# Time-major B products in five of eight states instead of four: a selective-scan kernel on one Trainium2 core

## What was changed

Bodies are taken in pairs. In the first of a pair n = 1 and 3 are turned, as before; in the second n = 1, 2 and 3, so only n = 0 is multiplied on VectorE. The scaled values go round three buffers instead of two. In the second body TensorE forms the new batch, t = 1, after unit() and ahead of accumulate(gb, 0), and ScalarE scales it at s = 3 and 4. A pair loads three spread rows of B instead of four.

```diff
-TURNED, PLAINS = (1, 3), (0, 2)
-PLAIN, TURNS = len(PLAINS), len(TURNED)
+TURNED, PLAINS = ((1, 3), (1, 2, 3)), ((0, 2), (0,))
+PLAIN, TURNS = sum(map(len, PLAINS)), sum(map(len, TURNED))
+SCALED = 3
...
-        scaled = sb("scaled", [128, TURNS, TC, DI])
+        scaled = sb("scaled", [128, SCALED, TC, DI])
...
+        def plain(odd, nn):
+
+            return odd * len(PLAINS[0]) + PLAINS[odd].index(nn)
+
+        def turned_at(odd, t):
+
+            return odd * len(TURNED[0]) + t
...
-                    def turn_scaled(gb, t, d):
-
-                        s = TURNED[t] * DT + d
+                    def turn_scaled(gb, gp, odd, t, d):
+
+                        s = TURNED[odd][t] * DT + d
+                        u = turned_at(odd, t)
                         pe.wait_ge(scan_done, gb * STEPS + s + 1)
                         for c in range(TC):
                             if d == 0:
-                                pe.wait_ge(scaled_ready, (gb * TURNS + t) * TC + c + 1)
-                            mm = pe.matmul(ps[:, A0 + s % FREE_A, c * 128:(c + 1) * 128], scaled[:, t, c, d * 128:(d + 1) * 128],
+                                pe.wait_ge(scaled_ready, (gp * TURNS + u) * TC + c + 1)
+                            mm = pe.matmul(ps[:, A0 + s % FREE_A, c * 128:(c + 1) * 128], scaled[:, u % SCALED, c, d * 128:(d + 1) * 128],
                                            ident, is_transpose=True, start=c == 0, stop=c == TC - 1, skip_group_check=True)
                         mm.then_inc(b_turned, 1)
...
+                        if odd:
+                            for d in range(DT):
+                                turn_scaled(gb, gp, odd, 1, d)
                         if first:
                             pe.wait_ge(y_evac, ONE + it * (KH * DT) + kh * DT)
                         accumulate(gb, 0, start=first)
                         for d in range(DT):
-                            turn_scaled(gb, 1, d)
+                            turn_scaled(gb, gp, odd, len(TURNED[odd]) - 1, d)
                         accumulate(gb, 1)
...
-                    def scale_turned(kh, i, gb, t, c):
+                    def scale_turned(kh, i, gp, t, c):

                         k, j = stage(kh)[:2]
-                        act.wait_ge(b_turned, FREE_T + (gb * TURNS + t) * DT - (TURNS - 1) * DT)
+                        odd = i % 2
+                        u = turned_at(odd, t)
+                        back = SCALED if u >= SCALED else TURNS - (TURNS - 1 - u) // SCALED * SCALED
+                        act.wait_ge(b_turned, FREE_T + (gp * TURNS + u + 1 - back) * DT)
                         act.wait_ge(bt_ready, KP * (it + 1))
                         act.wait_ge(turn_ready, it * BODIES_L + kh * BODIES + c + 1)
-                        nc.scalar.activation(scaled[:, t, c, :], du_turned(kh)[:, c, :], ACT.Copy,
-                                             scale=bt[:, bass.ds(((k * NH + j) * TC + c) * N + i * BODY + TURNED[t], 1)])\
+                        nc.scalar.activation(scaled[:, u % SCALED, c, :], du_turned(kh)[:, c, :], ACT.Copy,
+                                             scale=bt[:, bass.ds(((k * NH + j) * TC + c) * N + i * BODY + TURNED[odd][t], 1)])\
                             .then_inc(scaled_ready, 1)
...
-                            if s // DT in TURNED:
-                                act.wait_ge(scan_done, gs - FREE_A + 1)
+                            if s // DT in TURNED[odd]:
+                                act.wait_ge(scan_done, gs + 1 if s // DT - 1 in TURNED[odd] else gs - FREE_A + 1)
                                 to = a_side[:, s % SLOTS_T, :]
...
                             if s < 3:
                                 for c in ((0, 1), (2,), (3,))[s]:
-                                    scale_turned(kh, i, gb, 0, c)
-                            if s == 2:
-                                copy_b(1, gb)
+                                    scale_turned(kh, i, gp, 0, c)
+                            if s == 2 and not odd:
+                                copy_b(1, gp)
                             elif s == 8 and not (last and kh + 1 == KH):
-                                copy_b(0, gb + 1)
+                                copy_b(0 if odd else 2, gp + odd)
+                            if odd and 3 <= s < 5:
+                                scale_turned(kh, i, gp, 1, 2 * s - 6)
+                                scale_turned(kh, i, gp, 1, 2 * s - 5)
                             if 5 <= s < 5 + TC:
-                                scale_turned(kh, i, gb, 1, s - 5)
+                                scale_turned(kh, i, gp, len(TURNED[odd]) - 1, s - 5)
...
+                                if kh + 1 < KH:
+                                    positive_and_log()
+                                times_b(0)
+                                for nn in range(BODY):
+                                    scan(nn, 0)
+                                    scan(nn, 1)
+                                    if nn + 1 in PLAINS[odd]:
+                                        times_b(nn + 1)
+                                    scan(nn, 2)
```

More of the change, by code:

```diff
@@ L253, in _ @@
                         k, j = stage(kh)[:2]
-                        with sp.Fori(0, BODIES) as i:
-                            gb = it * BODIES_L + kh * BODIES + i
+                        with sp.Fori(0, BODIES // 2) as pair:
+                            gp = it * (BODIES_L // 2) + kh * (BODIES // 2) + pair
                             def row(n):
                                 return rows_bc[k, bass.ds(n, 1), j * HALF:(j + 1) * HALF].to_broadcast([128, HALF])
[L261 to L264, removed]
+                            for odd in range(2):
+                                for m in range(BODY):
+                                    n = (pair * 2 + odd) * BODY + m
+                                    if m in PLAINS[odd]:
+                                        p = plain(odd, m)
+                                        sp.wait_ge(b_ready, gp * PLAIN + p + 1)
+                                        sp.sem_inc(space_seen, 1)
+                                        sp.dma_start(brep[:, p, :], row(n)).then_inc(b_copied[p], 16)
+                                    sp.wait_ge(hc_done, (gp * 2 + odd) * BODY + m + 1)
                                     sp.sem_inc(space_seen, 1)
[L266 to L269, removed]
+                                    sp.dma_start(crep[:, m, :], row(N + n)).then_inc(c_copied[m], 16)
                 sp.wait_ge(y_evac, ONE + (b + 1) * (depth * KH * DT))
@@ L394, in scan_body @@
                         gu = it * US + kh * BODIES + i
+                        gp, odd = it * (BODIES_L // 2) + kh * (BODIES // 2) + i // 2, i % 2
                         follows = not first or kh > 0
@@ L407, in scan_body @@
                         for d in range(DT):
-                            turn_scaled(gb, 0, d)
+                            turn_scaled(gb, gp, odd, 0, d)
                         if follows:
@@ L620, in keep_turn, with copy_b @@
                                              ps[:, bank, 0:DI], ACT.Copy).then_inc(turn_ready, 1)
-                    def copy_b(p, gb):
-                        act.wait_ge(b_copied[p], 16 * (gb + 1))
-                        act.wait_ge(mult_done, gb * PLAIN + p + 1)
+                    def copy_b(p, gp):
+                        act.wait_ge(b_copied[p], 16 * (gp + 1))
+                        act.wait_ge(mult_done, gp * PLAIN + p + 1)
                         nc.scalar.activation(ps[:, BB, :], brep[:, p, :], ACT.Copy).then_inc(b_ready, 1)
-                    def scale_turned(kh, i, gb, t, c):
+                    def scale_turned(kh, i, gp, t, c):
                         k, j = stage(kh)[:2]
-                        act.wait_ge(b_turned, FREE_T + (gb * TURNS + t) * DT - (TURNS - 1) * DT)
+                        odd = i % 2
+                        u = turned_at(odd, t)
+                        back = SCALED if u >= SCALED else TURNS - (TURNS - 1 - u) // SCALED * SCALED
+                        act.wait_ge(b_turned, FREE_T + (gp * TURNS + u + 1 - back) * DT)
                         act.wait_ge(bt_ready, KP * (it + 1))
                         act.wait_ge(turn_ready, it * BODIES_L + kh * BODIES + c + 1)
-                        nc.scalar.activation(scaled[:, t, c, :], du_turned(kh)[:, c, :], ACT.Copy,
-                                             scale=bt[:, bass.ds(((k * NH + j) * TC + c) * N + i * BODY + TURNED[t], 1)])\
+                        nc.scalar.activation(scaled[:, u % SCALED, c, :], du_turned(kh)[:, c, :], ACT.Copy,
+                                             scale=bt[:, bass.ds(((k * NH + j) * TC + c) * N + i * BODY + TURNED[odd][t], 1)])\
                             .then_inc(scaled_ready, 1)
@@ L681, in _ @@
                     act.wait_ge(v_sum, it * DT + 1)
-                    copy_b(0, it * BODIES_L)
+                    copy_b(0, it * (BODIES_L // 2))
```

(37 more changed lines are left out.)

## The computation

```python
delta = softplus(einsum('bkrl,kdr->bkdl', dts, dt_w) + dt_b)
A = -exp(A_logs)
h = exp(d_t[..., None] * A) * h + (d_t * u_t)[..., None] * B_t[:, :, None, :]
y_t = einsum('bkdn,bkn->bkd', h, C_t)
```

## Baseline

| | |
|---|---|
| median of 3 runs | 28227.9 us |
| the profiled execution's own time | 28305.69 us |
| its span | 28303.8 us |
| mean granted TensorE clock | 0.933 |
| TensorE (PE) busy | 24389.1 us, 86% |
| VectorE (DVE) busy | 23150.0 us, 82% |
| ScalarE (ACT) busy | 19980.7 us, 71% |
| GpSimd (POOL) busy | 19280.5 us, 68% |
| chain that ended last | PE 28%, DVE 22%, issue 22%, POOL 13%, ACT 11% |

### Profiler output for the unedited kernel

How to read it: one execution, slowest core, us unless ns; L and a number is a source line. 1 busy time by engine, 2 the same in 40 slices (tenths; PEclk the granted TensorE clock), 3 DMA queues, 4 the chain that set the end, 5 groups by cost and what they waited for, 6 DMA issues and landing times.

```text
span 28303.8 us, 379548 instructions
## 1 busy us (share of the span) xinstructions
PE 24389.1 (86%) x77112; PEld 11777.3 (42%) x77112; DVE 23150.0 (82%) x20304; ACT 19980.7 (71%) x34928; POOL 19280.5 (68%) x9940
## 2 busy tenths in 40 slices
PE   8888888888888888888888888888888888888888
PEld 4444444444444444444444444444444444444444
DVE  8888888888888888888888888888888888888888
ACT  7777676766777666666777776767767777666766
POOL 7666666666766666666776666666667666666666
PEclk9999999999999999999999999999999999999999
DMA  2222222222222222222222222222222222222222
GB/s 81 69 69 69 69 70 69 70 69 66 81 71 69 69 69 69 69 70 69 66 81 70 69 69 69 70 69 70 69 65 82 70 69 70 69 69 70 69 69 65
DMA packets 1021206, 1983.30 MB, mean 70 GB/s; under 512 B 114832, under 2 KB 114960, under 8 KB 1014032
## 3 DMA queue, kind: packets, MB, share of 16 engines
q1 hardware_dynamic: 1019408, 1962.36, 22.9%
HBM read 1939.88 MB, written 22.02 MB: 69 GB/s over the span
## 4 chain that ended last, share of the span: by engine, by line
PE 28%; DVE 22%; issue 22%; POOL 13%; ACT 11%; DVEq 1%; POOLq 1%; ACTq 0%; DMA 0%; SPq 0%
PE ps L389 13%; DVE hb L863 11%; POOL hb L1044 10%; PE ps L305 8%; DVE hb L843 5%; DVE y L808 4%; PE ps L382 3%; ACT scaled L634 3%; POOL work L1010 2%; ACT a_side L663 2%; ACT y L612 2%; ACT ps L663 1%; PE ps L295 1%; PE ps L337 1%; PE ps L289 1%
## 5 line engine op out<-in xcount | busy, mean ns | idle before, releaser
L1044 POOL TENSOR_TENSOR hb<-hb,crep 128x1536 f32<-128x1536 f32 x4608 | 15892.4, 3454 | 1677.0 <-DVE hb L863 1474.3
L389 PE MATMUL ps<-hb,cst 128*128 128x512 f32 x27648 | 13749.6, 636 | 1869.8 <-POOL hb L1044 1408.9
L389 PEld LDWEIGHTS ps<-hb,cst 128*128 128x128 f32 x27648 | 5166.2, 200 | 7453.0 <-issue 5453.2
L663 ACT ACTIVATE ps<-work,a_neg 128x512 f32<-128x512 f32 x6912 | 4726.5, 684 | 3389.1 <-DVE hb L863 3325.8
L634 ACT ACTIVATE scaled<-xnr,bt 128x384 f32<-128x384 f32 x9216 | 5474.8, 606 | 0.0
L1040 POOL COPY carry<-hb 128x3 f32 x2304 | 437.6, 190 | 6938.3 <-DVE hb L863 6933.2
L663 ACT ACTIVATE a_side<-work,a_neg 128x512 f32<-128x512 f32 x6912 | 4848.9, 714 | 0.0
L863 DVE TENSOR_TENSOR_SCAN hb<-a_side,carry,ps 128x512 f32<-128x512 f32 x3456 | 4214.0, 1261 | 682.7 <-PE ps L382 675.4
L382 PE MATMUL ps<-cst,scaled 128*128 128x128 f32 x27648 | 4038.5, 283 | 784.9 <-DVE hb L863 698.7
L863 DVE TENSOR_TENSOR_SCAN hb<-a_side,ps 128x512 f32<-128x512 f32 x3456 | 4013.0, 1203 | 822.7 <-PE ps L382 785.2
L382 PEld LDWEIGHTS ps<-cst,scaled 128*128 128x128 f32 x27648 | 3225.7, 144 | 2753.6 <-issue 1246.2
(11 more groups left out here) (118 smaller groups left out, 18169.0 us busy)
## 6 DMA issues: line engine op xcount, KB each, us to landing
crep<-rows_bc SPq DMA_DIRECT2D x4608, 256.0 KB, 3.2
brep<-rows_bc SPq DMA_DIRECT2D x2304, 256.0 KB, 3.3
wout<-w_out SPq DMA_DIRECT2D x36, 1641.0 KB, 7.1
wscan<-w_scan SPq DMA_DIRECT2D x36, 870.0 KB, 4.5
win<-w_in SPq DMA_DIRECT2D x36, 785.0 KB, 4.9
rows_bc<-xd SPq DMA_DIRECT2D x144, 128.0 KB, 2.0
x<-x_in SPq DMA_DIRECT2D x4, 768.0 KB, 5.7
out<-x SPq DMA_DIRECT2D x4, 768.0 KB, 4.4
```

The lines of the kernel that those rows point to most:

```text
L389: mm = pe.matmul(ps[:, Y0 + d, :], ident, hb[:, m, d, :], start=start, stop=stop)
L663: nc.scalar.activation(to, delta(kh)[:, s % DT, :], ACT.Exp, scale=a_neg[:, bass.ds(k * N * DT + i * STEPS + s, 1)]).then_inc(exp_done, 1)
L1044: pool.tensor_tensor(hb[:, nn, :, :], hb[:, nn, :, :], spread_c(crep, nn), ALU.mult)\
```

## Expected

The prediction took TensorE as the new bound in carry pairs and GpSimd's pace without the carry; 288 pairs of each kind, 288 x 0.6 = 173 us (0.6%), led to 28,060 us expected, range 27,860 to 28,300 us.

## On the chip

New time over old: 0.9909, so faster.

| | before | after |
|---|---|---|
| median | 28221.25 us (4 runs, 28211.42 to 28266.55) | 27971.12 us (4 runs, 27965.74 to 27975.06) |
| span of the profiled run | 28303.8 us | 27972.1 us |
| mean granted TensorE clock | 0.933 | 0.943 |

The ratio is 0.9909 with a 95% interval of 0.9896 to 0.9921: 250 us faster. The profiled run of before was some 80 us longer than its median, so the two traces lie further apart (332 us) than the medians.

The account below looks back on a forecast made before the run.

Parts of the forecast that it names:

- the bound moves to TensorE instead of falling: Carry pairs: VectorE would need 34.2 us, but TensorE 35.7 us of the 36.2 us, after 973 us of added transposes overall.
- a carry pair gains about 0.5 us: Two bodies starting from the carry: TensorE's 34.0 + 1.7 = 35.7 us against 36.2 us leaves about 0.5 us gained.
- was to give some more: Fourth body of a half: one accumulation of y less gives some more gain; no separate size stated.
- The way to the other side that I had named: Second bodies: in-order new transposes delay the last batch, about 0.5 us a pair, 290 us, giving 28,515 us; slower 0.21.
- the first body of each half stays as it is: First bodies, where the clock falls to 0.85 and VectorE waits for accumulation and store, were to stay unchanged.
- a pair without the carry gains 0.1 us: Pairs of bodies without the carry: GpSimd keeps its pace, so 0.1 us a pair is gained.

## Afterwards

### Why the prediction was right in its range and wrong in its steps

The kernel got 250 us faster, 0.9%; I had said 168 us, with a range that holds 27971.12 us. The direction held, and so did the reason for a small gain: the bound moves to TensorE instead of falling. Where the gain arises did not. That the sum came near is in part luck, as misses of either sign offset each other.

**The main cause.** VectorE gives up 576 multiplies, 1,000 us, but three engines are nearly full, and the same products cost TensorE 12 more transposes in every second body. With a multiply of the same size left in place and all else changed, the kernel took 28399.84 us, 0.39% over before; without it 27971.12 us. So the multiplies are worth 370 to 430 us and the added work takes back some 110 us. The transposes hold back part of the rest: with nine of the twelve left out the kernel took 27626.02 us, 345 us less by the medians and 400 us by the ratios, about half of the 750 us that did not arrive. The rest was not separated. In the second to fourth bodies of zero stages (those that start from zero), where the cut transposes changed the sum by only 0.14 us, GpSimd's pace is the likely bound: it was busy 17.34 us of 18.23 us in a third body before, and 18.13 us of 18.67 us in a fourth body after.

Whole stages, which hold the first bodies too, show where the time went (means in us over 36 layers; stage 7 is the last of a layer and is taken to the end of its last scan):

| stage | before | after | multiply kept | nine transposes cut |
|---|---|---|---|---|
| zero, four a layer | 76.00 | 75.41 | 76.52 | 74.69 |
| carry (1, 3, 5) | 76.97 | 76.14 | 77.15 | 74.55 |
| stage 7 | 77.05 | 73.28 | 77.44 | 71.99 |

Of the 332 us between the two traces, zero stages give 4 x 36 x 0.59 = 85 us, carry stages 3 x 36 x 0.83 = 90 us, and stage 7 alone 36 x 3.77 = 136 us; the last 21 us lie outside the scan. A pair of bodies gained 0.30 us without the carry and 0.41 us with it in stages 1, 3 and 5, against 0.1 and 0.5 us forecast, but not in the bodies that I had named; and stage 7, for which I had no term of its own, gained 1.9 us a pair.

**The step that a carry pair gains about 0.5 us, as its busy times add up: wrong.** I added busy times, 34.0 + 1.7 = 35.7 us of TensorE against 36.2 us. The second and fourth bodies took 18.35 us after 18.11 and 18.13 before. A third and a fourth body together took 36.46 us, 0.2 us more than before. The fourth body, which has one matmul for y less and was to give some more, took as long as the second. The sum leaves out that TensorE's row starts anew with GpSimd's product, in each body, and that VectorE's last three scans (3.6 us) stand behind the third batch. VectorE was busy 16.50 us of such a body of 18.35 us, where it had been busy 17.95 us of 18.10 us: it had 1.45 us less to do and waited 1.70 us more. When the new batch was put ahead of unit(), TensorE's matmuls for the next stage, VectorE's waits for the batches went from 1.37 and 0.27 us to 0.35 and 1.32 us, and the time stayed (27982.74 us). With nine transposes fewer such a body took 17.65 us: the length of TensorE's row is what holds it. The way to the other side that I had named, TensorE in order holding back the last batch, is what happened here, at 0.2 us a pair instead of 0.5. In stage 7, where TensorE has no unit() and none of the next stage's transposes, the second body fell from 17.64 to 16.87 us: there a body that lost a multiply did get shorter.

**The step that the first body of each half stays as it is: wrong.** First bodies of carry stages fell from 22.60 to 21.33 us, in stage 7 from 24.03 to 21.81 us: 3 x 1.27 + 2.22 = 6.0 us a layer, 217 us in 36. First bodies of zero stages got 0.59 us longer, which takes back 4 x 36 x 0.59 = 85 us. Timelines of TensorE in the first body of one carry stage, before and then after (24.87 and 22.63 us long, both above the mean):

```profile
4989.93 4.54 PE L389 MATMUL ps<-hb,cst 128*128 128x512 f32 x6 [2.27 <-POOL hb L1044]
...
5001.59 5.48 PE L389 MATMUL ps<-hb,cst 128*128 128x512 f32 x6 [2.37 <-ACT y L612]
```

```profile
4920.05 4.50 PE L401 MATMUL ps<-hb,cst 128*128 128x512 f32 x6 [1.38 <-POOL hb L1069]
...
4931.71 4.33 PE L401 MATMUL ps<-hb,cst 128*128 128x512 f32 x6 [2.38 <-ACT y L628]
```

TensorE waited 2.27 us for GpSimd's product of the stage before, now 1.38 us, and the accumulation behind the store of y took 5.48 us, now 4.33 us (2.74 us at full clock). GpSimd enters the new stage less late. That is not all gain: the fourth body before and the first one after such a border trade time. With the multiply kept the first carry bodies fell too, to 21.79 us, while the fourth zero bodies rose to 19.36 us. So the two are best taken together: a fourth zero body and the first carry body behind it took 41.44 us before, 40.11 us after, 41.55 us with the multiply kept. It is the time that VectorE gives up that gains 1.3 us there (4 x 36 x 1.33 = 192 us). At the three borders from carry to zero it is 38.47 us before and 39.51 us after, 39.83 us with the multiply kept and 37.98 us with nine transposes cut: there TensorE's added work costs more than the multiply brings. How the gain splits between an earlier product and a faster clock no run separates.

**The step that a pair without the carry gains 0.1 us, as GpSimd keeps its pace: too small.** The second to fourth bodies of zero stages fell from 55.37 to 54.19 us together, 4 x 36 x 1.18 = 170 us, of which the longer first bodies took back 85 us. (The fourth body stands in this sum and in that of the border above, so the two don't add up.) With the multiply kept they took 55.18 us, so its removal brings 1.0 us of it. Timelines of GpSimd, before, in the third and the fourth body of a zero stage:

```profile
5116.67 0.19 POOL L1040 COPY carry<-hb 128x3 f32 x1 [0.34 <-DVE hb L863]
...
5134.90 0.19 POOL L1040 COPY carry<-hb 128x3 f32 x1 [0.35 <-DVE hb L863]
```

and after, in the third and the fourth body:

```profile
5046.28 0.19 POOL L1065 COPY carry<-hb 128x3 f32 x1 [0.35 <-DVE hb L888]
...
5064.09 0.20 POOL L1065 COPY carry<-hb 128x3 f32 x1
```

VectorE's multiply for n = 2 stood between the second and the third scan of n = 1, and GpSimd, which is busy 17.34 us of 18.23 us there, waited for the third. Without the multiply, in the fourth body, it doesn't. Over all 144 zero stages this wait of GpSimd in the second to fourth bodies came to 1.92 us a stage before, 0.40 us after and 1.55 us with the multiply kept: its removal saves GpSimd 1.15 us of waiting, against 1.0 us of time. The two are close; no run took this wait away by itself.

**Half clock.** I had left the clock out of the middle of the stages. Of the 828 bodies that are not first in a stage and not last in a layer, 75 had a mean granted clock below 0.95 before, all in zero stages, and 15 after. Such a body of before (a zero stage's third) took 20.0 us instead of 18.2. TensorE's timeline shows why:

```profile
4798.73 4.54 PE L389 MATMUL ps<-hb,cst 128*128 128x512 f32 x6 [1.90 <-POOL hb L1044]
...
4804.42 2.74 PE L389 MATMUL ps<-hb,cst 128*128 128x512 f32 x6
```

After a wait of 1.90 us for GpSimd one accumulation runs at 4.54 us, with a mean granted clock of 0.61, the next again at 2.74 us, with 1.00. If each of the 60 that are gone had cost those 1.8 us, that would be 108 us of the profiled runs' gain, an upper estimate from one body, and it overlaps the terms above. The count alone does not give the time, though: with the new batch ahead of unit() there were 55 such bodies, 40 more than in the changed kernel, and it took only 12 us longer, since what the fourth zero bodies lost (19.14 us after 18.65) the first carry bodies behind them mostly gave back (20.74 us after 21.33). The Trainium skill, TensorE: Matmul & The Clock Gate, What's actually happening, says that TensorE idles at 1.2 GHz and activity brings 2.4 GHz; the rows agree, 5.48 us at a granted clock of 0.50 in the first body above against 2.74 us at 1.00 for the same six records. But more work on TensorE is not what brought the time: with the multiply kept it did all of it, at a clock of 0.937 and with 51 such bodies, and lost.

### What to carry to other kernels

When work moves from one nearly full engine to another, the sum of busy times is not the bound: follow the second engine's program order from the result that releases it each round to the instruction that the first one waits for, and see whether the moved work lies on that stretch. Then price every kind of stage by itself, its first body included: here the last stage of each layer, one in eight, gave 136 of 332 us. TensorE and GpSimd prepare no next stage there, which is the likely reason. Bodies on both sides of a border trade time, so read them together. A run that keeps the removed instruction and one that cuts the added ones give both prices at once.

### What the runs showed of the hardware

- TensorE was busy 17.20 us of the 18.35 us of the fourth carry body, and weight loads 9.31 us, 51%. The Trainium skill, Perfetto Trace Analysis, Identifying the Most-Contended Engine, would judge TensorE's headroom by MFU (the matmul arithmetic done, as a share of the peak) and the weight loads' busy share rather than by the matmuls' busy share. In this stretch of f32 matmuls the timeline shows TensorE without a gap for 15.8 us, and nine transposes fewer brought 0.71 us: here the matmuls' own row was a better guide than the weight loads' share. MFU was not worked out.
- The three batches of 12 transposes in that body took 1.77, 1.53 and 1.47 us; I had priced one at 1.69 us, from the kernel before. At the shortest, 576 x 1.47 = 847 us. The busy time of all these transposes rose by 703 us, from 4038.5 to 4741.9 us.
- Twelve transposes and four scalings more in every second body, with no multiply given up, cost the kernel 110 us, though the transposes' batches alone come to some 850 us. Part of the work fell into time in which TensorE had waited: between the traces its busy time rose by 405 us, from 24389.1 to 24794.5 us, while the span rose by 80 us, so it idled 325 us less. And the accumulations, of the same number, took 179 us less (13749.6 to 13570.4 us).
